# Sixteen-head attention block: the value product's place among the tiles of a TensorE schedule

### Which function is being tuned?

```python
def attn(x):                                   # x: (32, 512, 256), HEADS = 16, HEAD_DIM = 16
    Q, K, V = (lora_linear(x, ...).reshape(N, S, HEADS, HEAD_DIM) for ...)
    energy = einsum('nqhd,nkhd->nhqk', Q, K) / sqrt(16.0)
    a = softmax(energy, axis=-1)
    out = einsum('nhqk,nkhd->nqhd', a, V).reshape(N, S, EMBED)
    return lora_linear(out, Wo, bo, Ao, Bo)

def ffn(x):
    light = local_attn(ln(x), Wqkv, Wout_l)    # windows of 64, keys of three windows, 8 heads of 64
    sq, iq = route(x, rt_q, 128); skv, ikv = route(x, rt_kv, 256)
    heavy = heavy_attn(x[br, iq], x[br, ikv], skv, ...) * sq[..., None]
    return null_q_everywhere.at[br, iq].set(heavy) + light

x = layernorm(x + attn(x))
x = layernorm(x + ffn(x))
```

### Which lines change?

The value product of a round moves from step k = 1 of the next round to its step k = 0, right behind both score products and ahead of that step's tiles. In a round with no tile in step k = 0 the order on TensorE stays as it was. In rounds with one (m = 1 a query projection, 2 the output projection, 4 a value projection, 5 a transpose and a local projection, 6 and 8 a local projection, 10, 12, 14 and 15 transposes of local exponentials) the tile now follows the value product. Nothing else is changed.

```diff
@@ -950,7 +950,7 @@
                                             ins = nc.tensor.matmul(PS[:, a, :], qs[1 - par][rows, slot, t * P:(t + 1) * P], ks[1 - par][rows, slot, :],
                                                                    start=True, stop=True)
                                         ins.then_inc(s_s1, 1)
-                                    if "cur" in has and k == 1 and m:
+                                    if "cur" in has and k == 0 and m:
                                         values(m - 1)
                                     for name in tiles_of(m, k, has):
                                         tile(name)
```

### What does the profiler show before the change?

One profiled execution on the slowest core, in us unless ns is written; L12 is line 12 of the kernel. 1 busy time (PEld: TensorE's weight loads), 2 busy tenths in 40 slices (PEclk: granted clock), 3 DMA queues, 4 the chain that ended last, 5 costly groups with the idle time before them and its releaser, 6 DMA issues. The chain is left out here.

```text
span 4880.6 us, 76833 instructions
## 1 busy us (share of the span) xinstructions
PE 4339.8 (89%) x27192; PEld 2672.7 (55%) x27192; DVE 3103.3 (64%) x6175; ACT 2532.9 (52%) x5407; POOL 1289.9 (26%) x1367
## 2 busy tenths in 40 slices
PE   3799999999999999999999999999998529999998
PEld 1355555555555555555555555555554318888887
DVE  3566666666666666666666666666663466766665
ACT  0355555555555555555555555555566524444443
POOL 1022222222222222222222222222222114344433
PEclk8899999999999999999999999999999759999998
DMA  3222222121222212122211222211110011222221
GB/s 108 75 64 70 72 62 66 62 62 62 69 67 66 65 62 62 62 65 74 62 62 62 68 70 68 66 62 62 59 39 14 15 38 64 65 73 76 73 65 61
DMA packets 192662, 307.38 MB, mean 63 GB/s; under 512 B 40416, under 2 KB 80288, under 8 KB 192288
## 3 DMA queue, kind: packets, MB, share of 16 engines
q1 hardware_dynamic: 192288, 302.48, 19.8%
HBM read 182.52 MB, written 117.70 MB: 62 GB/s over the span
## 5 line engine op out<-in xcount | busy, mean ns | idle before, releaser
L695 DVE TENSOR_REDUCE nmax<-PS 128x2 f32<-128x1024 f32 x1024 | 1252.3, 1223 | 705.8 <-PE PS L950 705.4
L584 ACT ACTIVATE probs<-PS 128x1024 f32<-128x1024 f32 x1024 | 1048.0, 1023 | 565.8 <-PE PS L937 562.3
L531 POOL TENSOR_TENSOR pl_own<-pl_own,recl 128x768 f32<-128x768 f32 x192 | 281.5, 1466 | 1183.2 <-DVE recl L757 1183.2
L937 PE MATMUL PS<-qs,ks 50*128 50x512 f32 x2048 | 517.5, 502 | 28.8 <-ACT probs L584 25.8
L804 PE MATMUL PS<-probs,vx 128*17 128x512 f32 x4096 | 540.8, 600 | 0.0
L950 PE MATMUL PS<-ks,qs 48*128 48x512 f32 x2048 | 441.7, 426 | 65.2 <-DVE nmax L695 47.0
L563 ACT ACTIVATE pl_own<-PS,nml 128x256 f32<-128x256 f32 (+1 forms) x768 | 337.1, 450 | 111.0 <-DVE nml L706 64.5
L937 PEld LDWEIGHTS PS<-qs,ks 50*128 50x128 f32 x2048 | 192.4, 185 | 362.8 <-issue 255.5
L912 PE MATMUL PS<-qk,vl 128*64 128x256 f32 (+3 forms) x2560 | 229.0, 325 | 95.7 <-ACT qk L624 95.4
L912 PEld LDWEIGHTS PS<-qk,vl 128*64 128x64 f32 x2560 | 190.5, 139 | 216.8 <-ACT qk L624 192.3
L205 PE MATMUL PS<-xlT,wl 128*128 128x512 f32 x512 | 224.7, 439 | 68.1 <-DVE xlT L763 68.1
(11 more groups left out here) (232 smaller groups left out, 8977.0 us busy)
## 6 DMA issues: line engine op xcount, KB each, us to landing
parts_d<-parts SPq DMA_DIRECT2D x256, 256.0 KB, 2.0
qs<-parts_d SPq DMA_DIRECT2D x768, 64.0 KB, 2.2
ks<-parts_d SPq DMA_DIRECT2D x768, 64.0 KB, 2.2
xT_s<-in_xT_dram SPq DMA_DIRECT2D x32, 512.0 KB, 3.7
xn<-in_x_dram SPq DMA_DIRECT2D x32, 512.0 KB, 3.8
norm_d<-xn SPq DMA_DIRECT2D x32, 512.0 KB, 2.6
light_d<-x SPq DMA_DIRECT2D x32, 512.0 KB, 3.2
norm<-norm_d SPq DMA_DIRECT2D x32, 512.0 KB, 4.9
```

Of the source, the lines that this page charges most:

```text
L531: nc.gpsimd.tensor_tensor(wide, wide, recl[:, h, 0:3].rearrange("p (j a) -> p j a", a=1) .broadcast_to([P, 3, 2 * P]), ALU.mult).then_inc( ...
L584: nc.scalar.activation(probs[:, 2 * (n % 3):2 * (n % 3) + 2, :], PS[:, 2:4, :], ACT.Exp).then_inc(s_p, 1)
L695: nc.vector.reduce_max(top[:, u // 2 % 4, u % 2, :], PS[:, 0:2, :], AX.X, negate=True).then_inc(s_max, 1)
L937: ins = nc.tensor.matmul(PS[:, 2 + a, :], ks[par][rows, slot, t * P:(t + 1) * P], qs[par][rows, slot, :], start=True, stop=True)
```

### How long did it take before?

| | us |
|---|---|
| time before, median of 3 runs (lowest, highest) | 4893.03 (4892.91, 4896.12) |
| the profiled execution: its own time | 4882.3 |
| its span | 4880.6 |
| TensorE matmuls busy | 4339.8 (89%) |
| VectorE busy | 3103.3 (64%) |
| ScalarE busy | 2532.9 (52%) |
| GpSimd busy | 1289.9 (26%) |

### What happened to the run time?

Change in run time: -0.36%.

The changed kernel took 4874.67 us (median of 8 runs, 4862.95 to 4886.11), the kernel before beside it 4892.97 us (8 runs). The ratio is 0.9964, 95% interval 0.9948 to 0.998: 18.3 us faster. The forecast was 4904 us, 11 us slower. The traces are single executions whose spans differ by 9.1 us (4880.6 and 4871.5): the one before is among the fastest of its kernel. Sums from them show where time goes; the size of the gain is that of the medians.

The account below looks back on a forecast made before the run. TensorE was taken to bound the main part, busy 9 tenths of nearly every slice. The time before, 4893 us, plus a 10.6 us loss at m = 6 and otherwise about 0, gave near 4904 us, range 4889 to 4921.

Parts of the forecast that it names:

- No work is removed; the value matmuls and the tile merely trade places.: Where step k = 0 holds a tile: 1.05 us of value matmuls swap with it; the tile ends about 1 us later.
- A loss of 0.33 us at m = 6: At m = 6: local scores, needing the projection's bank, start near 1551.03 instead of 1550.70; 10.6 us lost in 32 passes.
- Gain about 0 at m = 10, 12, 14: Transposes' 0.42 us wait is filled; the wait before the windows' value product (0.97 us) grows by as much.
- The rival that would keep the filled wait (4853 us): At m = 10, 12, 14: the filled 0.42 us is kept, 40 us gained; chance 0.09 for faster by over 0.2%.
- About even at m = 8.: At m = 8: a hand-over to VectorE like that at m = 6 comes out about even.
- Nothing at m = 2: At m = 2: the output projection feeds a chain whose end VectorE sets anyway, so no term in the sum.

### Why was the prediction wrong?

The forecast was 4904 us, a sum of one small loss and several zeros; measured were 4874.67 us, 18.3 us faster than before (ratio 0.9964, interval 0.9948 to 0.998), an outcome that had been given a chance of 0.09.

**The main cause.** TensorE's matmuls come in these rounds in three forms: the scores work on two halves of 64 rows, projections and transposes use the whole array, and the value product uses 17 columns in each of four column groups. Each change of form costs time, and the new order has one change fewer in six rounds of each pass. Before, the value product stood between two whole-array tiles (scores, tile, value product, tile, scores: four changes); after, the two tiles follow each other (scores, value product, tiles, scores: three).

The price is 0.2 us for one change more: with the value product put into the middle of a single projection, where nothing waits for anything, the half round (from the start of one pair of transposed score matmuls to the next) grew from 3.24 to 3.44 us. It shows in the distance from start to start: 0.33 us from the last projection matmul to the value product and again behind the first one after it, where 0.23 is usual. The value product isn't cheaper next to the scores, though both use only a part of the array: it starts 0.33 us behind them, as a projection does, while scores behind scores start after 0.23 us. So what counts is the number of changes.

Apart from round 4 (m = 4), the half rounds with two tiles got shorter by 0.08 to 0.24 us each, and outside that round the 28 full passes shrank from 2907.3 to 2885.4 us, 0.78 us a pass, while m = 6 with its one tile stayed at 3.24 us. With the value product moved later instead, behind both tiles, the same half rounds got as short (4.00, 7.02, 4.61, 2.72 us for m = 1, 2, 5, 15), except at m = 8, where the later tile had to wait and the half round grew from 3.43 to 3.62 us. So the saving doesn't come from the product being earlier. The Trainium skill, page "TensorEngine Tiling (Array Packing)", section "Key Properties" under "Tiling Modes", says that changing the tiling mode drains TensorE; the trace agrees in that every change of form costs time, 0.10 us ahead of the product and 0.11 us behind it.

**No work is removed; the value matmuls and the tile merely trade places.** This is the step that failed. The sum took every matmul at its duration and the order as free. The rows to see it were in the trace before: 0.23 us from start to start within a projection, 0.32 to the value product, 0.33 behind the first matmul after it. The forecast had no term for that. The saving is 0.78 us a pass outside round 4, by estimate about 25 us over 32 passes, and part of it was lost again in round 4 (below).

**A loss of 0.33 us at m = 6 (10.6 us in all), because the local scores wait for the bank of the projection ahead.** Wrong by bank arithmetic. The pair of score tiles takes the banks of the second and third tiles ahead of it, not of the last one. After the change they started at 1543.62 us, while VectorE still took the last projection's bank until 1543.85. The half round stayed 3.24 us.

**Gain about 0 at m = 10, 12, 14: the wait moves from the transposes to the product behind them.** Right: 0.42 + 0.97 us became 1.42 us, and the half rounds stayed 5.30, 5.23 and 5.02 us. The rival that would keep the filled wait (4853 us) is refuted by the same numbers.

**About even at m = 8.** Nearly so: the half round went from 3.43 to 3.35 us, the next is 0.16 us longer and the one after it 0.16 shorter.

**Nothing at m = 2, since VectorE sets the end of the chain that the output projection feeds.** Wrong twice. The half round of m = 2 itself got 0.19 us shorter. And the later output projection moved waits in round 4, for which the sum had no term: 0.18 to 0.79 us ahead of its first plain scores, 2.27 to 1.47 us ahead of its local projection. At full clock its first half even went from 8.02 to 7.85 us, but its mean rose, since TensorE's granted clock falls there in some passes. Before, 10 of 28 passes were slow in round 4, in matmuls behind the 2.27 us wait; after, 13 of 28, now with the value product itself at the lower level (1.91 instead of 1.05 us), and ahead of the value projection, where all of it counts. A stretch of a pass at full clock after the change, and the same stretch of a slow one:

```profile
1287.00:1291.00 4.00, 3.12 (x21) 1.60 (x22) 4.00 (x7) 3.94 (x6) 2.44 (x3) 1.00 0.52 197
...
1519.00:1523.00 4.00, 3.21 (x13) 0.97 (x12) 4.00 (x7) 2.90 (x5) 2.53 (x3) 0.61 0.41 156
```

(Length; busy time of TensorE's matmuls, its weight loads, VectorE, ScalarE and GpSimd; granted clock; DMA share; GB/s.) Both passes have the same waits up to there (0.22 and 0.79 us); the clock is 1.00 in the one and 0.61 in the other. Round 4 gave back 7.8 us of the 21.9 saved outside it. With the order of round 4 alone put back, the kernel took 4846.95 us (ratio 0.9921), and round 4 321.5 us instead of 346.2.

**Which passes fall to the lower clock.** The order alone doesn't say. With the code of rounds 3 and 4 as before and their waits within 0.03 us, 10 of 28 passes were slow before, 7 in the kernel with the value product inside the projection, and 21 with the value product moved later and only other rounds shortened, which took nearly the whole gain (4887.51 us, ratio 0.9997). The clock records of the traces show what differs. In each of the eight traces all changes of level lie on one evenly spaced grid of moments, which the passes don't shift. Take where round 4 begins between two grid moments, as a share from 0 to 1. In the four kernels with a wait of 2.3 us in round 4, 65 passes begin between 0.83 and (past 1) 0.24, and 59 of these are slow; of the 47 others none is. In the four with a wait of 1.3 to 1.5 us, 38 begin between 0.43 and 0.70, and 35 are slow; of the 74 others one is. The Trainium skill, page "TensorE: Matmul & The Clock Gate", Part 1, describes the clock's activity window as free-running, not reset by the kernel, and the traces agree.

So the position in time decides most of it. The changed kernel did worse than the one with round 4 put back partly because 15 of its passes begin in the sensitive part, against 5. At full clock the order of round 4 is worth 7 us over 28 passes (11.48 against 11.23 us a pass); the other 17.7 of the 24.7 us between the two come with the slow passes.

**What stays open.** The sensitive part of the grid was read from the same traces that it explains, and no run moved it on purpose: one that was to shift the passes by 0.34 us failed to. How much of the 17.7 us is position, and how much is that a slow pass costs more when the value product stands ahead of the value projection (1.94 against 1.46 us on average), isn't separated. Why round 4 is 0.17 us shorter at full clock wasn't traced further than to its waits, which fell from 2.45 to 2.26 us in sum. The times of the changed kernel and of the one with round 4 put back came again in a second kernel each (4874.1 and 4842.57 us).

### What carries over to other kernels?

Matmuls of the same form (same part of the array: whole, halves by rows, groups of columns) are best issued next to each other: count the changes of form in an order, not only its waits, and read their price as the distance from start to start. Two different partial forms side by side are a change too. A gain of some tenths of a per cent on TensorE can be taken back by its clock, so look at the granted clock behind each wait in several repeats of a loop, and don't credit an order with a difference that comes from where its passes fall in time. Put work that nobody waits for behind, not ahead of, the tile that feeds the waiting engine. Bank reuse is to be counted by place in the rotation, one tile at a time.

### What did the hardware show unexpectedly?

- One change of form more between whole-array matmuls (128 by 128 weights) and the four-column-group product: 0.20 us in all, 0.10 ahead and 0.11 behind, with all operands ready.
- From scores on halves of 64 rows to the four-column-group product it is 0.33 us from start to start, against 0.23 to more scores of the same form: two partial forms side by side pay as well.
- Equal waits, different clock: in one kernel the same 2.3 us wait was followed by matmuls 0.23 us apart in some passes and 0.43 us apart in others. 7, 10 and 21 of 28 slow passes came with the same code in these rounds, and where the round began on the grid of the clock's changes tells nearly all slow passes from the others: 94 of 95 begin in the sensitive parts, with 9 fast ones.
- An extra pair of score matmuls, 0.23 us, left its half round at 2.37 us, as TensorE had waited 0.18 us there for ScalarE.
